# A graph network of two layers: sums over edges kept on chip, straight edge code, first rows from x, two tiles in each VectorE and ScalarE instruction of the edges

**Profiler page.** How to read it: one execution, slowest core, us unless ns; L and a number is a source line. 1 busy time by engine, 2 the same in 40 slices (tenths; PEclk the granted TensorE clock), 3 DMA queues, 4 the chain that set the end, 5 groups by cost and what they waited for, 6 DMA issues and landing times.

```text
span 1006.5 us, 13210 instructions
## 1 busy us (share of the span) xinstructions
PE 824.4 (82%) x3622; PEld 626.5 (62%) x3622; DVE 748.5 (74%) x1303; ACT 368.8 (37%) x608; POOL 415.6 (41%) x407
## 2 busy tenths in 40 slices
PE   0677887877774999979787888888887999999993
PEld 0444554554453999968555555555555779899892
DVE  5699989989996793448688999999996335435255
ACT  1345444545542441321244454454552321111122
POOL 0666666767670010011467776777782000000001
PEclk9799889999997999979799999999999899999996
DMA  8987788788876404002767777777775211010011
GB/s 280 294 217 203 219 228 222 215 245 220 215 188 163 181 1 167 1 1 93 233 196 209 228 212 204 226 217 210 223 206 129 73 63 63 1 63 1 1 43 60
DMA packets 63576, 156.36 MB, mean 155 GB/s; under 512 B 11757, under 2 KB 12013, under 8 KB 63154
## 3 DMA queue, kind: packets, MB, share of 16 engines
q0 software_dynamic: 30912, 95.46, 35.2%
q1 hardware_dynamic: 32626, 60.42, 18.6%
HBM read 134.97 MB, written 20.87 MB: 155 GB/s over the span
## 4 chain that ended last, share of the span: by engine, by line
PE 40%; DVE 32%; issue 15%; DMA 8%; POOL 2%; ACT 1%; POOLq 1%; DVEq 1%; another core or an unknown queue 1%; SPq 0%; ACTq 0%
PE bank L541 30%; DVE msg_lo L1058 12%; DVE raw L1089 9%; DMA raw<-xb_dram,idx_now 4%; PE bank L559 3%; DVE hot L1052 2%; PE bank L572 2%; DVE attr_lo L988 2%; DMA raw<-table_dram,idx_now 1%; DVE attr_hl L988 1%; POOL raw L463 1%; PE bank L573 1%; DMA stage<-sum_dram 1%; PE bank L625 1%; DMA sum_dram<-sums 1%
## 5 line engine op out<-in xcount | busy, mean ns | idle before, releaser
L858 ACT ACTIVATE msg_hi<-raw 128x512 fp32r<-128x512 f32 x336 | 210.8, 628 | 263.2 <-DVE raw L1089 168.2
L1089 DVE TENSOR_TENSOR raw<-bank,raw 128x512 f32<-128x512 f32 x336 | 230.0, 684 | 41.2 <-PE bank L559 17.6
L572 PE MATMUL bank<-msg_hi,hot 128*128 128x512 f32 x336 | 165.7, 493 | 109.6 <-DVE msg_lo L1058 72.4
L1058 DVE SCALAR_TENSOR_TENSOR msg_lo<-raw,msg_hi 128x512 fp32r<-128x512 f32 x336 | 229.1, 683 | 0.0
L463 POOL DMA_INDIRECT raw<-xb_dram,idx_now x168 | 177.5, 1056 | 109.2 <-issue 54.2
L463 POOL DMA_INDIRECT raw<-table_dram,idx_now x168 | 188.1, 1120 | 81.8 <-issue 49.7
L572 PEld LDWEIGHTS bank<-msg_hi,hot 128*128 128x128 f32 x336 | 65.3, 194 | 221.8 <-DVE msg_lo L1058 130.7
L496 POOL TENSOR_TENSOR moments<-moments,minus_half 128x1 f32<-128x1 f32 x32 | 20.2, 632 | 314.3 <-DVE moments L1165 314.3
L573 PE MATMUL bank<-msg_lo,hot 128*128 128x512 f32 x336 | 136.9, 408 | 0.0
L559 PE MATMUL bank<-We_hi,attr_hl 128*128 128x512 f32 x168 | 84.5, 503 | 6.0 <-DVE attr_hl L988 3.9
L559 PE MATMUL bank<-V1e_hi,attr_hi 128*128 128x512 f32 x168 | 69.2, 412 | 3.8 <-DVE attr_lo L988 2.8
(11 more groups left out here) (151 smaller groups left out, 1439.0 us busy)
## 6 DMA issues: line engine op xcount, KB each, us to landing
attr_sb<-in_attr SPq DMA_DIRECT2D x86, 128.0 KB
attr_sb<-in_attr SPq DMA_DIRECT2D x43, 256.0 KB
Wg_raw<-in_Wg SPq DMA_DIRECT2D x3, 1536.0 KB, 6.6
sum_dram<-sums POOLq DMA_DIRECT2D x14, 257.0 KB
sum_dram<-sums POOLq DMA_DIRECT2D x14, 256.0 KB
stage<-sum_dram SPq DMA_DIRECT2D x4, 768.0 KB, 8.0
sum_dram<-zero_rows SPq DMA_DIRECT2D x11, 256.0 KB, 7.9
raw<-xb_dram,idx_now POOLq DMA_INDIRECT x168
```

Of the source, the lines that this page charges most:

```text
L572: nc.tensor.matmul(acc, h, msg_hi[L][:, t % MSG, :], start=start, stop=False)
L858: nc.scalar.activation(msg_hi[L][:, t % MSG, :], raw[L][:, t % RAW, :], ACT.Relu).then_inc(relued[L], 1)
L1058: nc.vector.scalar_tensor_tensor(msg_lo[L][:, t % MSG, :], raw[L][:, t % RAW, :], 0.0, msg_hi[L][:, t % MSG, :].bitcast(F32), ALU.max, ALU ...
L1089: nc.vector.tensor_tensor(raw[L][:, t % RAW, :], e_bank[t % EDGE_BANKS][:, :], raw[L][:, t % RAW, :], ALU.add).then_inc(added[L], 1)
```

**Old kernel.**

| | before |
|---|---|
| median of 3 runs | 1008.54 us (1008.47 to 1009.34) |
| the profiled execution's own time | 1008.1 us |
| its span | 1006.5 us |
| TensorE busy | 824.4 us (82%) |
| VectorE busy | 748.5 us (74%) |
| ScalarE busy | 368.8 us (37%) |
| GpSimd busy | 415.6 us (41%) |
| mean granted clock of TensorE | 0.951 |

**Computes.**

```python
def _L0_gnn_ref(x, edge_attr, edge_index, W_e, b_e, W1, b1, g1, beta1, W2, b2, g2, beta2, eps):
    src, dst = (edge_index[0], edge_index[1])
    msg = jax.nn.relu(x[src] + edge_attr @ W_e + b_e)               # edge_attr: 21250 x 64
    aggr = jax.ops.segment_sum(msg, dst, num_segments=x.shape[0])
    h = (1.0 + eps) * x + aggr
    h = jax.nn.silu(_bn(h @ W1 + b1, g1, beta1))                    # _bn: over the nodes
    h = h @ W2 + b2
    return jax.nn.silu(_bn(h, g2, beta2))
def _L1_gnn_ref(h, edge_index, edge_attr, W1, b1, W2, b2, ...):
    m_in = jnp.concatenate([h[src], edge_attr], axis=1)             # edge_attr: 21250 x 128
    m = jax.nn.relu(m_in @ W1.T + b1) @ W2.T + b2
    agg = jax.ops.segment_sum(m, dst, num_segments=h.shape[0])
    # a GRU cell of agg and h, then a fixed batch norm, added to h
x = _layernorm(x + _L0_gnn_ref(...))
x = _layernorm(x + _L1_gnn_ref(...))
```

**Patch.** The sums of all nodes stay in SBUF, feature-major (`agg`): of each group's window ScalarE copies the sums from PSUM, TensorE transposes them, and VectorE adds them to the window's place in `agg`. In layer 0 `agg` begins as (1 + eps) x, transposed block by block during the first edges; in layer 1 GpSimd sets it to zero. No accumulation in DRAM, no loading back. The number of edges to a node, which was counted in layer 0 and carried through DRAM, is counted in layer 1. The edge loops of all engines are written out, 167 tiles instead of 168, and GpSimd takes the indices from `src_sb` itself instead of a copy. The first 12 tiles of layer 0 gather from x, and TensorE adds the edge bias to their products; x plus bias for the others is made between the first edges instead of ahead of them. VectorE's addition and low part and ScalarE's high part take two tiles (a unit, 1024 elements in each partition) in one instruction, with the same rings (8 rows, 4 banks, 4 messages), which are now four, two and two units deep. Two splits of W1 instead of six are done ahead of the MLP, the others in it, between those of W2.

The core of the diff (SyncE, the semaphores' list, the features' loads, the degrees and the path for edges outside their window are left out):

```diff
-TILES = -(-E // (P * 2 * GROUP)) * 2 * GROUP
-GROUPS = TILES // GROUP
-STEP = 2 * GROUP
-STEPS = TILES // STEP
+JOIN = 2
+TILES = -(-E // P)
+GROUPS = -(-TILES // GROUP)
 CHUNK = 4
-ROWS = (-(-N // P) + 1) * P
+CHUNKS = -(-TILES // CHUNK)
+UNITS = -(-TILES // JOIN)
 BLOCKS = -(-N // P)
 
 
 RAW, EDGE_BANKS, MSG, HOT, RING = 8, 4, 4, 3, 3
 
-RELU_LAG, SUM_LAG = 6, 8
-ADD_LAG = 4
+LOW_LAG, SUM_LAG = 2 // JOIN, 4 // JOIN
+FROM_X = 12
...
+            sp.dma_start(src_sb[:, :], src[:, 0:TILES]).then_inc(src_in, 16)
+            sp.dma_start(dst_i[:, :], dst).then_inc(dst_in, 16)
...
-            def accumulate(L, g, slot, very_first):
-                first_node = pool.value_load(dst_i[0:1, bass.ds((g - 1) * GROUP, 1)], min_val=0, max_val=ROWS - P)
-                summed_there = in_register("one", g)
-                landed = in_register("other", 16 * (g - 1))
-                pool.wait_ge(start_out[L], 16 * (STARTS, ROWS // P)[L])
-                pool.wait_ge(sum_out[L], summed_there)
-                if not very_first:
-                    pool.wait_ge(accumulated[L], landed)
-                pool.dma_start(sum_dram[L][bass.ds(first_node, P), :], sums[L][:, slot, 0:width[L]],
-                               accum_op=ALU.add).then_inc(accumulated[L], 16)
...
+            def gather(L, t):
+                table = tables[L]
+                if L == 0 and t < FROM_X:
+                    table = x
+                else:
                     wait_table(L)
-                    if j % GROUP == 0:
-                        pool.wait_ge(idx_copied[L], copied)
-                    wait(pool, low[L], slot_read)
-                    pool.indirect_dma_start(raw[L][:, j % RAW, :], None, tables[L],
-                                            bass.IndirectOffsetOnAxis(ap=idx_now[:, j:j + 1], axis=0)
-                                            ).then_inc(gathered[L][j % RAW], 16)
-                    if j % GROUP == GROUP - 2 and (not first or half):
-                        accumulate(L, it * 2 + half, 1 - half, first)
+                wait(pool, low[L], -(-(t - RAW + 1) // JOIN))
+                pool.indirect_dma_start(raw[L][:, t % RAW, :], None, table,
+                                        bass.IndirectOffsetOnAxis(ap=src_sb[:, t:t + 1], axis=0)
+                                        ).then_inc(gathered[L][t % RAW], 16)
...
+                        for k in range(KD):
+                            nc.gpsimd.memset(agg[1][:, k, :], 0.0).then_inc(agg_zero, 1)
+                        nc.gpsimd.memset(deg_r[:, :].bitcast(F32), 0.0).then_inc(agg_zero, 1)
...
+            def edge_product(L, u):
+                wait(pe, added[L], u - EDGE_BANKS // JOIN + 1)
...
+                    if L == 0 and t < FROM_X:
+                        if t == 0:
+                            pe.wait_ge(be_split, 1)
+                        passes += [(ones_row[:, :], be_hi[:, :]), (ones_row[:, :], be_lo[:, :])]
...
+            def sum_product(L, u):
+                pe.wait_ge(low[L], u + 1)
...
+            def turn_window(L, g):
+                pe.wait_ge(window_copied[L], g + 1)
+                wait(pe, window_added[L], g)
+                if L == 0 and g == 0:
+                    pe.wait_ge(agg_start, BLOCKS)
+                for k in range(KD):
+                    tr = nc.tensor.transpose(turn_bank[:, k * P:(k + 1) * P], sums[L][:, g % 2, k * P:(k + 1) * P],
+                                             ident[:, :])
+                tr.then_inc(window_turned[L], 1)
...
+                for u in range(UNITS + SUM_LAG + TURN_AFTER):
+                    if u < UNITS:
+                        edge_product(L, u)
+                    if L == 0:
+                        for b in range(u * JOIN, min(BLOCKS, (u + 1) * JOIN)):
+                            turn_x(b)
+                    if L == 0 and u == 12:
+                        pe.wait_ge(left_ready, 1)
+                        nc.tensor.matmul(misc[0:1, 16:17], left_n[:, 0:1], ones[:, 0:1], start=True,
+                                         stop=True).then_inc(left_counted, 1)
+                    if 0 <= u - SUM_LAG < UNITS:
+                        sum_product(L, u - SUM_LAG)
+                    for g in range(GROUPS):
+                        if last_unit(g) + SUM_LAG + TURN_AFTER == u:
+                            turn_window(L, g)
...
+            def copy_window(L, g):
+                act.wait_ge(summed[L], last_unit(g) + 1)
+                if g >= 2:
+                    act.wait_ge(window_turned[L], g - 1)
+                copy(sums[L][:, g % 2, :], sum_bank[g % 2]).then_inc(window_copied[L], 1)
...
+            def message_high(L, u):
+                tiles = unit_tiles(u)
+                act.wait_ge(added[L], u + 1)
+                wait(act, summed[L], u - MSG // JOIN + 1)
+                a, b = tiles.start % MSG, tiles.start % RAW
+                nc.scalar.activation(msg_hi[L][:, a:a + len(tiles), :], raw[L][:, b:b + len(tiles), :],
+                                     ACT.Relu).then_inc(relued[L], 1)
...
+            def low_messages(L, u):
+                tiles = unit_tiles(u)
+                dve.wait_ge(relued[L], u + 1)
+                a, b = tiles.start % MSG, tiles.start % RAW
+                nc.vector.scalar_tensor_tensor(msg_lo[L][:, a:a + len(tiles), :], raw[L][:, b:b + len(tiles), :], 0.0,
+                                               msg_hi[L][:, a:a + len(tiles), :].bitcast(F32), ALU.max,
                                                ALU.subtract).then_inc(low[L], 1)
...
+            def add_products(L, u):
+                tiles = unit_tiles(u)
+                for t in tiles:
+                    wait_gathered(dve, L, t)
+                dve.wait_ge(add_mm[L], u + 1)
+                a, b = tiles.start % EDGE_BANKS, tiles.start % RAW
+                rows = raw[L][:, b:b + len(tiles), :]
+                nc.vector.tensor_tensor(rows, banks[:, a:a + len(tiles), :], rows, ALU.add).then_inc(added[L], 1)
+            def add_window(L, g):
+                first_node = dve.value_load(base_i[0:1, g:g + 1], min_val=0, max_val=N - P)
+                if g == 0 and L == 0:
+                    dve.wait_ge(agg_start, BLOCKS)
+                elif g == 0:
+                    dve.wait_ge(agg_zero, KD + 1)
+                dve.wait_ge(window_turned[L], g + 1)
+                if g:
+                    dve.wait_ge(window_added[L], g)
+                here = agg[L][:, :, bass.ds(first_node, P)]
+                nc.vector.tensor_tensor(here, feature_major(turn_bank), here, ALU.add).then_inc(window_added[L], 1)
+                if L == 1:
+                    if g:
+                        dve.wait_ge(degree_added, g)
+                    here = deg_r[:, bass.ds(first_node, P)]
+                    nc.vector.tensor_tensor(here, degree_bank[0:2, 0:P], here.bitcast(F32), ALU.add).then_inc(degree_added, 1)
+            def make_xb(q):
+                xs = slice(q * XB, (q + 1) * XB)
+                dve.wait_ge(x_in_done[q], 16)
+                if q == 0:
+                    dve.wait_ge(be_in, 16)
+                nc.vector.tensor_tensor(xb[:, xs, :], x_in[:, xs, :], be_bc[:, :].unsqueeze(1).broadcast_to([P, XB, D]),
+                                        ALU.add).then_inc(xb_ready, 1)
...
             def edges(L):
-                indices(L, 0, 0)
-                low_features(L, 0, 0)
-                edge_step(L, 0, True)
-                with dve.Fori(1, STEPS) as it:
-                    edge_step(L, it, False)
-                for j in range(STEP, STEP + RELU_LAG):
-                    if j - ADD_LAG < STEP:
-                        add_product(L, STEPS - 1, j - ADD_LAG)
-                    message_parts(L, STEPS - 1, j - RELU_LAG)
+                for c in range(2):
+                    low_features(L, c)
+                one_hots(L, 0)
+                chunk, hots = 2, 1
+                for u in range(UNITS + SUM_LAG + ADD_AFTER):
+                    if u < UNITS:
+                        add_products(L, u)
+                    if L == 0 and u == 8:
+                        count_left()
+                    if L == 0 and u == 16:
+                        left_flag()
+                    if L == 0 and u * JOIN < XQ:
+                        for q in range(u * JOIN, min(XQ, (u + 1) * JOIN)):
+                            make_xb(q)
+                    if 0 <= u - LOW_LAG < UNITS:
+                        low_messages(L, u - LOW_LAG)
+                    while chunk < min(CHUNKS, chunks_in(u + 1) + 1):
+                        low_features(L, chunk)
+                        chunk += 1
+                    while hots < min(CHUNKS, chunks_in(u + 1)):
+                        one_hots(L, hots)
+                        hots += 1
+                    for g in range(GROUPS):
+                        if last_unit(g) + SUM_LAG + ADD_AFTER == u:
+                            add_window(L, g)
+                    if L == 0 and u == UNITS + SUM_LAG:
```

(124 more changed lines are left out.)

426 lines of the change are left out of this document (173 added, 253 removed).

**Forecast.** The prediction took VectorE to bound the kernel in the edges. Layer 0 was to save 37 us, layer 1 23, the MLP to give 3 back: 1008 - 37 - 23 + 3 = 951, stated as 948 us, 8 times in 10 between 918 and 976.

**Outcome.** Change in run time: +4.8%.

| | before | after |
|---|---|---|
| median | 1009.61 us (10 runs) | 1058.24 us (9 runs, 1055.69 to 1061.01) |
| ratio to before | | 1.0482, 95% interval 1.0455 to 1.0509 |
| span of the profiled execution | 1006.5 us | 1063.7 us |

The change makes the kernel 4.8% slower, 49 us. The runs of this study come from three chips, on which the kernel before took 1009.6, 999.2 and 1008.5 us; so kernels are compared by their ratio to the kernel before on the same chip, on the premise that all kernels differ between chips by the same share. Times of traces from different chips are good to about 1%; the profiled execution of after was itself 7 us slower than the median.

What follows compares the result with a forecast made beforehand.

Steps and rivals of the forecast that it cites:

- a gain of 0.07 us for each joined pair of instructions: VectorE in the edges: one 1024-element instruction costs twice 0.60 us less one fixed part of 0.07 us.
- I take 2.95 us a pair: Edge loops: two tiles cost VectorE 2.86 us, taken as 2.95 because of the gathers; 84 pairs are 248 us.
- VectorE's own work: VectorE in the edges: about 1.13 us per 1024-element instruction, so 1.13 + 1.13 + 0.60 = 2.86 us a pair.
- The ring of gathered rows: Edge loops: eight rows become four pairs, so a gather is asked for about 6.3 us before its rows are added.
- what the gathers need to land: Edge loops: a gather took 4.9 us to land once issued, against about 6.3 us from request to addition.
- first addition near 14 us: Start of layer 0: the gather needs only the indices, so the first addition moves from 29.58 us to near 14.
- The 0.14 us a tile called idle: VectorE in layer 0's edges: of 1.64 us a tile, 1.50 is instructions and 0.14 idle from loop turns.
- The tails: Behind each layer's edges: on-chip copy, transposition and addition take about 9 us from last sum to product instead of 20.
- the weight splits moved into it: MLP: more weight splits fall into it, costing perhaps 3 us back.
- The sum: Whole kernel: layer 0's unbroken products start near 295 us instead of 331.6; 1008 - 37 - 23 + 3 = 951, stated as 948.
- The way to slower: Edge loops: gathers asked for later and in pairs take 9 us, a pair 3.7 instead of 3.28, kernel 1020 us; slower 0.05.

**Why the prediction was wrong.**

The forecast was 948 us, 61 below the kernel before; it came out 49 us above. The main cause is the pairs: with one tile in each instruction and all else of the change in place the kernel took 980.51 us on a chip on which the kernel before takes 999.24, 1.8% below it; with two tiles it is 4.8% above. So two tiles in an instruction cost 6.6% of the time, 67 us, where a gain of 0.07 us for each joined pair of instructions had been reckoned.

- **The step that failed: "I take 2.95 us a pair".** VectorE's own work was sized rightly, 1.13 us from one instruction on 1024 elements to the next, but the pair of tiles (a unit) took 3.54 us in layer 0 and 3.90 in layer 1, because the instructions wait more: 131.2 us ahead of the additions in all, instead of 41.2. Three further edits to the kernel with pairs take back 5.0 of the 6.6%:
  - *A new wait at the counts of edges in layer 1,* which the prediction did not see at all. TensorE counts each group's edges in a single bank of PSUM, and VectorE reads the counts out. Lags are counted in units, and a unit became two tiles; so the counts of a group were read out in the very turn in which TensorE wanted their bank again. TensorE stood 3 us in each group and VectorE 3.45 us after it, some 1.2 us of that because TensorE's clock had fallen to its lower level behind the wait (six matmuls 0.43 us apart instead of 0.23). With the window additions moved one unit ahead, one number in the code, the loss fell from 4.8 to 2.3%. In layer 1's edges, which had grown by 56 us, that took away 36 us.
  - *The ring of gathered rows.* The prediction named its depth, four pairs, and allowed 0.09 us a pair for it. With ten rows instead of eight, on top of the window additions moved, the kernel took 1.0070 times before instead of 1.0232: 1.6%.
  - *GpSimd's issue of the gathers.* The prediction counted what the gathers need to land, and took their issue for granted. An issue that begins while VectorE takes the low part of a message ends 0.82 us after that part, and the low part became twice as long: 1.33 us an issue in layer 0 instead of 1.06, with 0.30 us between two. Low parts of one tile again gave nothing with eight rows and 0.9% with ten: the ring hid what the issue cost.
  - The other 1.6%, the distance from the best kernel with pairs (0.9977 times before) to the one without (0.9817), was not traced to a cause; by the traces it lies in layer 1.
- **The start, "first addition near 14 us", 15 earlier.** It came at 18.39, 11 us earlier, and all of it was lost within six units, since the 13th tile's addition was 7.6 us later than before. The edge bias of the first 12 tiles is added by two more matmuls a tile, of one row each; they take time themselves, and until 56 us TensorE ran at the lower level of its clock. With these passes left out (the first 12 tiles then lack the bias) the 13th tile came 20 us earlier. A gather that starts earlier is worth only what the engine behind it can take.
- **The 0.14 us a tile called idle and put down to the turns of the loop** was only half idle. From 100 to 300 us of the kernel before, VectorE stood 8.9 us ahead of 123 additions, 0.07 us a tile; with one tile an instruction and written-out code it stood 0.0. The rest is VectorE's own: the instruction on layer 0's low features begins 0.71 us after the one ahead of it and the next 0.72 after it, not 0.60, in both kernels. What was saved went to the window additions, 0.60 us in 12 tiles, so that a tile takes 1.62 us in either layer, against 1.64 and 1.61 before.
- **The tails were about right.** From the last addition to the product layer 0 took 9.9 us instead of 24.6, and the like stretch of layer 1 became 12.7 us shorter: sums kept on chip save 27 us, where 22 were forecast. The stretch from the product to layer 1's first gather, which holds the MLP and the weight splits moved into it, took 4 us longer, where 3 were forecast; no run has the splits alone.
- **The sum.** Its own terms for layer 0 (14 to the first addition, 248 and 17 of edges, 9 to the product) give 288 us and not 295; the prediction calls some terms cautious, and 7 us do not bear on the outcome.
- **The way to slower was named, at 0.05.** A pair of 3.7 us was to give 1020 us; the measured mean of both layers is just that, 3.7 us, and the kernel took 1058. The 1020 does not follow: pairs of 3.7 instead of 3.28 us cost 35 us a layer, and with the forecast's 15 us at the start, 22 at the tails and 3 back that is 1045. The 15 us at the start did not come either, and 7.6 were lost there. Nor is the mechanism only the one named, gathers that arrive late: half of the loss is the stall at the counts. The chance was too low: a change that halves the number of steps in which three engines hand rings to each other also halves the depth of every ring that keeps its size.

**What to carry to other kernels.**

Joining two tiles in an instruction doubles the step of every ring and of every lag that is counted in steps; before doing it, count for each ring how many steps it has left, and for each single buffer who reads it in which turn and who wants it back in which. The saving (0.07 us of 1.20 here) has to be set against that. If two limits lie close to each other, taking away the one behind shows nothing until the one in front is gone: such an edit is judged again after the other. And a wait of a few us in TensorE is to be counted with the matmuls behind it, which may run at half the clock: here six of them started 0.43 us apart instead of 0.23.

**What the runs showed of the hardware.**

- GpSimd's issue of an indirect gather of 128 rows takes 0.94 us, with 0.30 us to the next. Begun while VectorE took a low part (an instruction with both inputs in SBUF), it ended 0.82 us (median) after that part's end, for parts of 512 elements as for 1024. Begun in an addition with one input in PSUM it was not held (0.95 us at 201.70 in an addition from 201.10 to 202.31). The Trainium skill, "SBUF — State Buffer", section "SBUF: two separate sides", says that VectorE and GpSimd share a pair of ports, that a VectorE instruction with two SBUF inputs contends for it with a GpSimd one that reads SBUF, and that the one that starts first holds it for the whole instruction while the other is blocked. The trace agrees where the low part came first: 1.76 us against 1.01 for issues begun inside and outside a low part (the gather's indices lie in SBUF). It does not show the reverse: the low part at 202.23 began 1.13 us after the addition, without a wait, while the issue of 201.70 was running.
- TensorE stayed at 1.2 GHz from 13.6 to 56 us although its matmuls' rows fill 9.13 of the 10 us from 40 to 50, and the granted clock of that stretch reads 1.00; without the one-row passes it rose at 22 us. In layer 1 it was at 1.2 GHz behind each wait of about 3 us (0.43 us between starts at 596.74 and 597.16). The Trainium skill, "TensorE: Matmul & The Clock Gate", Part 1, says that the clock has these two levels and that activity of the array releases the upper one. The trace agrees on the levels (0.43 and 0.23 us for 512 columns). That passes of one row delay the rise rests on one kernel without them (22 us) against six with them (43.9 to 56.4 us).
